# Turned rows copied between two other copies in local attention; table rows and sines made in the projection

## The edit

The projection gets three part buffers instead of two. The sines (ScalarE) move into its third chunk, the spreading of the table rows (GpSimd) ahead of the key loads, and the turns and copies of the table rows (TensorE, ScalarE) to its end; the heads lose them, with the waits that belonged to them. The clearing of the second pair of operands moves behind the constant forms and the angles. In local attention the copy of turned rows moves between the two copies of turned exponentials.

```diff
@@ -477,6 +477,7 @@
 
     CHUNKS = T // CH
     BATCHES = B - 1
+    SLOTS = 3
     Q, K, V = operands
     SCALE = float(HD) ** -0.5
     with s.ctx:
@@ -488,7 +489,7 @@
         XT = s.sb("XT", [P, 2, CH])
         F = {n: s.sb("f" + n, [P, 2, CH]) for n in "qk"}
         R = s.sb("R", [P, CH])
-        PT = {n: s.sb("pt" + n, [P, 2, 3, CH], BF16) for n in "qk"}
+        PT = {n: s.sb("pt" + n, [P, SLOTS, 3, CH], BF16) for n in "qk"}
         banks = kept.banks()
         pT = banks[0:2]
         pM = {n: banks[2 + 2 * k:4 + 2 * k] for k, n in enumerate("qkv")}
@@ -504,7 +505,7 @@
         made = {n: s.sem("made" + n) for n in "qkv"}
         taken = {n: s.sem("taken" + n) for n in "qkv"}
         split = {n: s.sem("split" + n) for n in "qk"}
-        stored = {n: s.sems("stored" + n) for n in "qk"}
+        stored = {n: s.sems("stored" + n, SLOTS) for n in "qk"}
         dve_step = s.sem("dve_step")
 
         with nc.Block() as block:
@@ -526,9 +527,9 @@
                     eng.dma_start(Q[0][first:first + n * HD, halves, b % GB, :], of_head).then_inc(signal, 16)
 
             def landed(eng, n, c):
-                for j in range(2):
-                    if c - (c - j) % 2 >= 0:
-                        eng.wait_ge(stored[n][j], 16 * ((c - (c - j) % 2) // 2 + 1))
+                for j in range(SLOTS):
+                    if c >= j:
+                        eng.wait_ge(stored[n][j], 16 * ((c - j) // SLOTS + 1))
 
             def last_chunk(eng, n, bands):
 
@@ -538,7 +539,7 @@
                     first = GROUP_ROWS * (GROUPS - 1) + band * HD
                     part = PART_PAIRS[band][0 if n == "q" else 1]
                     dst = Q[0][first:first + HD, j, GB - 1, :] if n == "q" else K[0][first:first + HD, GB - 1, j * CH:(j + 1) * CH]
-                    eng.dma_start(dst, PT[n][0:HD, j, part, :]).then_inc(first_in, 16)
+                    eng.dma_start(dst, PT[n][0:HD, c % SLOTS, part, :]).then_inc(first_in, 16)
 
             ALL = range(len(PART_PAIRS))
 
@@ -555,8 +556,8 @@
 
                     dst, place = (q_parts, c % 2 * B + c // 2) if n == "q" else (k_parts, c)
                     sp.wait_ge(split[n], c + 1)
-                    sp.dma_start(dst.rearrange("a p t -> p a t")[:, :, place * CH:(place + 1) * CH], PT[n][:, c % 2])\
-                        .then_inc(stored[n][c % 2], 16)
+                    sp.dma_start(dst.rearrange("a p t -> p a t")[:, :, place * CH:(place + 1) * CH], PT[n][:, c % SLOTS])\
+                        .then_inc(stored[n][c % SLOTS], 16)
 
                 kept.load_ident(sp, a)
                 load(0)
@@ -566,7 +567,7 @@
                     sp.dma_start(x_pad[:, 0, :], zeros_d).then_inc(zeroed, 16)
                 load(2)
                 load(3)
-                sp.wait_ge(cleared, 2)
+                sp.wait_ge(cleared, 1)
                 for c in range(CHUNKS - 1):
                     store("q", c)
                     store("k", c)
@@ -622,12 +623,18 @@
                     project(c)
                     if c + 2 < CHUNKS:
                         turn(c + 2)
+                pe.wait_ge(xt_ready, CHUNKS)
+                for half in range(2):
+                    for t in range(CT):
+                        kept.turn_row(pe, 0, half, t, pT[half])
                 pe.wait_ge(taken["v"], CHUNKS)
-                kept.turn_source(pe, pM["v"][1][:, 0:32])
+                for half in range(2):
+                    for t in range(CT):
+                        kept.turn_row(pe, 1, half, t, pM["v"][half])
                 for n in "qk":
                     pe.wait_ge(taken[n], CHUNKS)
-                pe.wait_ge(xt_ready, CHUNKS)
-                pe.wait_ge(cleared, 2)
+                pe.wait_ge(kept.rope_taken, 4)
+                kept.turn_source(pe, pM["v"][1][:, 0:32])
                 pe.wait_ge(group_in, 16 * 2 * len(RUNS) * GB)
                 for q in range(first.EARLY):
                     first.cross(pe, q)
@@ -656,21 +663,25 @@
                         act.wait_ge(made[n], c + 1)
                         if c > 1:
                             act.wait_ge(split[n], c - 1)
-                            act.wait_ge(stored[n][j], 16 * (c // 2))
+                        if c >= SLOTS:
+                            act.wait_ge(stored[n][c % SLOTS], 16 * (c // SLOTS))
                         nc.scalar.activation(F[n][:, j, :], pM[n][j][:, :], ACT.Identity, bias=b[:, :], scale=scale)
-                        nc.scalar.activation(PT[n][:, j, 0, :], pM[n][j][:, :], ACT.Identity, bias=b[:, :], scale=scale)\
+                        nc.scalar.activation(PT[n][:, c % SLOTS, 0, :], pM[n][j][:, :], ACT.Identity, bias=b[:, :], scale=scale)\
                             .then_inc(taken[n], 1)
                     act.wait_ge(made["v"], c + 1)
                     nc.scalar.copy(v_all[:, c * CT:(c + 1) * CT, :], pM["v"][j][:, :].rearrange("p (t d) -> p t d", t=CT))\
                         .then_inc(taken["v"], 1)
                     if c + 2 < CHUNKS:
                         take_turned(c + 2)
+                    if c == 2:
+                        kept.sines(act)
                 act.wait_ge(v_in, 16 * 2)
-                act.wait_ge(cleared, 2)
+                for n in range(4):
+                    kept.take_rows(act, n, n // 2, n % 2, (pT if n < 2 else pM["v"])[n % 2][:, :])
+                act.wait_ge(cleared, 1)
                 last_chunk(act, "q", ALL[3:])
                 last_chunk(act, "k", ALL[3:])
                 kept.take_source(act, pM["v"][1][:, 0:32])
-                kept.sines(act)
 
             @block.vector
             def _(dve):
@@ -681,9 +692,9 @@
                     j = c % 2
                     for n in "qk":
                         dve.wait_ge(taken[n], c + 1)
-                        if c > 1:
-                            dve.wait_ge(stored[n][j], 16 * (c // 2))
-                        parts = PT[n][:, j]
+                        if c >= SLOTS:
+                            dve.wait_ge(stored[n][c % SLOTS], 16 * (c // SLOTS))
+                        parts = PT[n][:, c % SLOTS]
                         st.then_wait(nc.vector.tensor_tensor(R[:, :], F[n][:, j, :], parts[:, 0, :], ALU.subtract))
                         st.then_wait(nc.vector.tensor_copy(parts[:, 1, :], R[:, :]))
                         nc.vector.tensor_tensor(parts[:, 2, :], R[:, :], parts[:, 1, :], ALU.subtract).then_inc(split[n], 1)
@@ -698,9 +709,9 @@
                     nc.gpsimd.memset(K[j][:, :, :], 1.0)
                     nc.gpsimd.memset(Q[j][:, :, :, :], 0.0).then_inc(cleared, 1)
                     if j == 0:
-                        pool.wait_ge(kept.dve_step, kept.FIRST_ANGLES)
-                kept.build_forms(pool)
-                pool.wait_ge(cleared, 2)
+                        kept.build_forms(pool)
+                        pool.wait_ge(kept.tables_ready, 1)
+                kept.spread_rows(pool)
                 for b in range(BATCHES):
                     landed(pool, "k", 2 * b + 1)
                     keys_of(pool, b, group_in if b < GB else batch_in)
@@ -709,7 +720,6 @@
                         queries_of(pool, b, group_in)
                 landed(pool, "k", CHUNKS - 2)
                 keys_of(pool, B - 1, batch_in, slice(0, CH))
-                kept.spread_rows(pool)
                 kept.finish_mixer(pool)
 
 
@@ -1192,23 +1202,13 @@
 
                 for q in range(first.EARLY, ROWS):
                     first.cross(pe, q)
-                    half, t = divmod(q - first.EARLY, CT)
-                    kept.turn_row(pe, 0, half, t, kept.banks()[6 + half])
                 pe.wait_ge(topped, first.ROWS - 1)
                 ahead = [(q, k) for q in range(AHEAD - ROWS) for k in range(2)]
                 for q, k in ahead[:RING]:
-                    if (q, k) == ahead[RING - 1]:
-                        pe.wait_ge(kept.rope_taken, 1)
                     cross(Unit(1), q, k)
-                pe.wait_ge(kept.rope_taken, 2)
                 turn_neg(Unit(0), 0)
-                for n, (q, k) in enumerate(ahead[RING:]):
+                for q, k in ahead[RING:]:
                     cross(Unit(1), q, k)
-                    if n < 2 * CT:
-                        kept.turn_row(pe, 1, n // CT, n % CT, pS[1][:, n // CT, :])
-
-                pe.wait_ge(kept.rope_taken, 4)
-                pe.wait_ge(kept.mix_taken, 1)
 
                 def unit(n, before, after, after2):
                     pe.wait_ge(neg_stored[n.z], NEGS * (n.h + 1))
@@ -1294,16 +1294,12 @@
                         if g == CLOSE_AT and not n.is_first() and after.exists():
                             take_out(before)
 
-                for half in range(2):
-                    kept.take_rows(act, half, 0, half, kept.banks()[6 + half])
                 take_neg(Unit(0))
                 act.wait_ge(neg_split[0], 1)
                 for r in range(MAX_ROWS):
                     row, part = GROUP_ROWS + BANDS + r, ROWS * r + GB * QT
```

(4 more changed lines are left out.)

## The computation

```python
# block 1
q, k, v = heads(x @ Wq + bq), heads(x @ Wk + bk), heads(x @ Wv + bv)
out = (softmax(q @ k.T / sqrt(8)) @ v) @ Wo + bo
# block 2, twice: one layer
qkv = shift_token(x) @ wqkv
q, k = rotary_xpos(l2norm(q) * qs, l2norm(k) * ksc)
o = softmax(mask(8 * q @ look_around(k).T)) @ look_around(v)
x = x + o @ wo
...
# block 3: rotary tables from theta
ang = arange(T)[:, None] * (theta / 220 * freqs_base())
cos, sin = cos(ang), sin(ang)
rot = stack([a * cos - b * sin, a * sin + b * cos], -1)
t = 1 + qk + 0.5 * qk * qk
attn = t / sum(t)
```

## The kernel as it stood

| | before |
|---|---|
| time, median of 3 | 1672.8 us (1669.83 to 1673.9) |
| profiled execution: time / span | 1672.56 us / 1670.2 us |
| TensorE matmul busy | 1545.9 us (93%) |
| VectorE busy | 1430.0 us (86%) |
| ScalarE busy | 1182.3 us (71%) |
| GpSimd busy | 797.4 us (48%) |
| mean granted TensorE clock | 0.974 of full speed |

### Its profile

How to read it: one execution, slowest core, us unless ns; L and a number is a source line. 1 busy time by engine, 2 the same in 40 slices (tenths; PEclk the granted TensorE clock), 3 DMA queues, 4 the chain that set the end, 5 groups by cost and what they waited for, 6 DMA issues and landing times. The chain is left out here.

```text
span 1670.2 us, 41149 instructions
## 1 busy us (share of the span) xinstructions
PE 1545.9 (93%) x15050; PEld 795.2 (48%) x15050; DVE 1430.0 (86%) x2982; ACT 1182.3 (71%) x2452; POOL 797.4 (48%) x614
## 2 busy tenths in 40 slices
PE   7799999999999999987999998999999989788897
PEld 4122223223322222244777676657767756444464
DVE  7899999999999999857999996779999978767665
ACT  6288888888888888865877886258888863457531
POOL 6412222222222213247888893378888954555311
PEclk9599999999999999998999999999999999899999
DMA  6214110000000000031223222322232222000001
GB/s 181 67 29 138 36 42 21 21 21 21 21 21 20 21 21 21 2 90 47 63 58 86 58 56 55 89 53 58 57 95 61 59 49 76 26 1 2 1 20 32
DMA packets 125226, 79.10 MB, mean 47 GB/s; under 512 B 51454, under 2 KB 111920, under 8 KB 124774
## 3 DMA queue, kind: packets, MB, share of 16 engines
q1 hardware_dynamic: 122758, 75.24, 17.3%
q10 hardware_dynamic: 1184, 0.71, 0.2%
q0 software_dynamic: 1088, 0.55, 0.1%
HBM read 42.65 MB, written 16.79 MB: 36 GB/s over the span
## 5 line engine op out<-in xcount | busy, mean ns | idle before, releaser
L1324 DVE TENSOR_REDUCE hd_top<-kept_pair 128x1 f32<-128x512 f32 x992 | 605.0, 680 | 26.6 <-PE kept_pair L1143 26.4
L1287 ACT ACTIVATE hd_E<-kept_pair 128x1024 f32<-128x1024 f32 x512 | 524.7, 1025 | 87.4 <-PE kept_pair L1162 66.2
L1179 PE MATMUL kept_pair<-hd_E,l_V 128*32 128x256 f32 x4096 | 327.6, 392 | 18.2 <-ACT hd_O L1262 18.0
L1143 PE MATMUL kept_pair<-l_K,l_Q 48*128 48x512 bf16 x992 | 326.0, 389 | 2.6
L1162 PE MATMUL kept_pair<-l_Q,l_K 50*128 50x512 bf16 x1024 | 310.2, 384 | 2.5 <-ACT hd_E L1287 1.5
L1090 POOL TENSOR_TENSOR hd_inv<-hd_OS,hd_minus 128x16 f32<-128x16 f32 x30 | 87.2, 2908 | 424.4 <-ACT hd_OS L1275 411.8
L2060 POOL TENSOR_TENSOR w_inv<-w_ss,w_mhalf 128x16 f32<-128x16 f32 x64 | 186.3, 2910 | 0.5 <-DVE w_ss L2133 0.5
L1954 ACT ACTIVATE kept_pair<-kept_pair,w_nb 128x128 f32<-128x128 f32 x512 | 178.4, 364 | 7.0 <-DVE w_nb L2146 5.2
L2049 POOL TENSOR_TENSOR w_C<-w_C,w_N 128x1024 f32<-128x1024 f32 x64 | 151.0, 2360 | 57.6 <-DVE w_N L2120 57.4
L1179 PEld LDWEIGHTS kept_pair<-hd_E,l_V 128*32 128x32 f32 x4096 | 81.8, 108 | 171.5 <-issue 124.8
L1162 PEld LDWEIGHTS kept_pair<-l_Q,l_K 50*128 50x128 bf16 x1024 | 58.9, 94 | 196.4 <-issue 183.2
(11 more groups left out here) (288 smaller groups left out, 2889.3 us busy)
## 6 DMA issues: line engine op xcount, KB each, us to landing
w_VA<-w_V SPq DMA_DIRECT2D x127, 128.0 KB, 2.3
l_Q<-q_parts SPq DMA_DIRECT2D x181, 32.0 KB
l_K<-k_parts SPq DMA_DIRECT2D x168, 32.0 KB
m<-early_rows SPq DMA_DIRECT2D x64, 64.0 KB, 1.7
f_H<-m SPq DMA_DIRECT2D x32, 128.0 KB, 2.9
f_X<-m SPq DMA_DIRECT2D x16, 256.0 KB, 3.1
q_parts<-pj_ptq SPq DMA_DIRECT2D x8, 384.0 KB, 3.1
k_parts<-pj_ptk SPq DMA_DIRECT2D x8, 384.0 KB, 3.4
```

The costliest lines, as they stand in the source:

```text
L1143: nc.tensor.matmul(px[:, :], Q[m.j][rows, m.z, b, t * P:(t + 1) * P], K[m.j][rows, b, k * 512:(k + 1) * 512], start=True, stop=True).then_ ...
L1179: last = nc.tensor.matmul(pO[VW * b:VW * b + VW, cols], V[n.j][:, b * NT + g, :], E[g % SLOTS][:, b, cols], start=(g == 0 and half == 0), ...
L1287: nc.scalar.activation(E[g % SLOTS][:, 2 * k:2 * k + 2, :], pS[k][:, :, :], ACT.Exp).then_inc(exped[k], 1)
L1324: nc.vector.tensor_reduce(top2[m.z][:, ROW_ORDER[q], k:k + 1], pX[slot][:, :], AX.X, ALU.max).then_inc(topped, 1)
```

## Measured

| | before | after |
|---|---|---|
| time, median | 1672.66 us (4 runs, 1669.83 to 1673.9) | 1657.9 us (4 runs, 1655.53 to 1659.54) |
| profiled execution: time / span | 1672.56 / 1670.2 us | 1659.54 / 1657.3 us |
| TensorE matmul busy | 1545.9 us (93%) | 1540.2 us (93%) |
| VectorE busy | 1430.0 us (86%) | 1432.3 us (86%) |
| ScalarE busy | 1182.3 us (71%) | 1189.4 us (72%) |

What follows compares the result with a forecast made beforehand. TensorE's stream was taken to close local attention's loop, with no engine quite full, and VectorE to pace the projection. Savings of 9.5 + 3.2 + 1 = 13.7 us, less 2 us for other waits, gave 1661 us, range 1655 to 1668.

Steps and rivals of the forecast that it cites:

- The gain of local attention: Local attention: rows' copy between the two exponentials' copies saves 0.16 us a tile, 9.5 us over about 60 undisturbed tiles.
- The loop: Local attention tile: TensorE's own stream closes the loop and gets the 0.16 us; ScalarE cannot start exponentials much sooner.
- The rival: Local attention: exponentials behind the maximum close the loop, tile gains nothing, projection loses 4 us more, 1677 us; slower: chance 0.04.
- The beginning of the heads: Start of the heads: 3.2 us gained, from row maxima and from the second turned rows with their copy waits.
- The first term: Start of the heads: eight row maxima take 9.14 us instead of 10.80 us without table rows turned between, 1.66 us back.
- The second, for the second set of turned rows and the waits for their copies: Start of the heads, ahead of the first scores: an estimated 1.5 us gained.
- The projection: Projection, where VectorE sets the pace: angle steps' saving against delayed casts, sines and row copies, net 1 us gained.
- the angle steps of block 3: Projection: the angle steps, no longer beside the memset, stop taking 1.86 us.
- the starving of VectorE by the sines on ScalarE: Projection, third chunk: sines (table load 1.28 us, about 1.3 us of small copies) can starve VectorE for an estimated 1.5 us.
- casts held up by memsets: Projection: later memsets delay a few casts instead of the angle steps; no separate size given.
- The four copies of table rows: Projection's end: four copies of 0.59 us precede the first maxima, counted within the net 1 us gain.
- the 2 us taken off for other waits: Whole kernel: 2 us deducted from the summed 13.7 us for what other waits swallow.

## Review

### Why the prediction was right in its result and wrong in one of its steps

The time was forecast at 1661 us with a range of 1655 to 1668 us, and 1657.9 us was measured.

**The main cause: the weighing products of local attention (the products with the values) no longer wait for a copy that stood last without need.** They wait for two copies of turned exponentials and one of turned rows from ScalarE. The rows' copy stood last though its data were ready first; between the two others it fits into ScalarE's wait. With this one line changed in the kernel before, the time was 1662.76 us instead of 1673.51 us (ratio 0.9932, interval 0.9909 to 0.9955). With all the rest of the change and the old order it was 1670.56 us (ratio 0.9983). So the order gives about three quarters of the gain by the times (10.75 of 14.8 us), and 10.0 of 12.9 us by the two traces.

**The gain of local attention, forecast at 0.16 us in each of about 60 tiles, 9.5 us.** The mechanism was right, and the sum came close, 10.0 us. An undisturbed tile gains more than forecast: it takes 7.92 us instead of 8.12 us, 0.20 us. TensorE's wait before the weighing fell by 0.17 us (0.93 to 0.76 us), and from the weighing's first weights to the next turns (904.46 to 905.54 us; before 903.14 to 904.25 us) another 0.03 us went. But fewer tiles gain: of the 61 intervals between the maxima of scores inside the two layers (without the first one, whose 1.88 us are a shift of the first maximum), 44 shrank by about 0.2 us or more and the others by next to nothing, on average 0.16 us. The two misses cancel.

**The loop.** The prediction said that TensorE's own stream closes the loop of a tile and not ScalarE's list. That ScalarE does not close it was shown by a spare copy of 0.30 us per tile, put where the rows' copy had stood: the period stayed at 7.92 us and the time was 1660.63 us. For TensorE the trace speaks: before, its products had a gap of 0.13 us ahead of the weighing, and in the changed kernel they leave none (8.00 us busy between 897 and 905 us, by ends that the profile models). The rival, in which the exponentials behind the maximum close the loop and the tile gains nothing, did not come true.

**The beginning of the heads, forecast 3.2 us, measured 5.2 us.** The first term was exact: the second half of the row maxima, with no table rows turned between its products, went from 10.80 to 9.14 us, 1.66 us. The second, for the second set of turned rows and the waits for their copies, was low, 3.5 us instead of an estimated 1.5 us: from the last of these maxima to ScalarE's table load for the exponentials it was 10.83 us (68.86 to 79.69 us) and is now 7.30 us (69.45 to 76.75 us). The granted clock there is 0.50, the lower of TensorE's two levels, in both kernels; at it a turned table row and the product beside it took 0.94 us a step (70.84 and 71.78 us are two starts), while the products without turns follow VectorE's maxima every 0.60 us, and the first scores had stood behind all eight such steps and the last rows' copy.

**The projection, forecast 1 us gained, measured 2.25 us lost: the step that failed.** VectorE's splits, the subtractions and casts that make the further bf16 parts, set the pace there. The prediction set the saving in the angle steps of block 3 against the starving of VectorE by the sines on ScalarE and against casts held up by memsets, and got the sign of the sum wrong. By the end of the last split the loss is between 1.1 and 3.2 us, over two traces of the old projection and three of the new one.
- VectorE did begin its splits sooner, at 12.52 us instead of 15.31 us. But GpSimd's clearing memsets, moved behind the angles, held one cast for 3.19 us instead of 0.51 us, and with a subtraction of 0.98 us instead of 0.69 us ahead of it that took all of the lead back: the second split ended at 19.44 us, before at 19.19 us. The prediction had named the delayed casts, without a price of their own.
- The sines starved VectorE by 1.87 us, close to the 1.5 us estimated, and the subtraction behind that took 1.40 us instead of 0.69 us beside GpSimd's spreading of the table rows (27.79 to 29.82 us), which the prediction had no term for.
- The four copies of table rows ahead of the first maxima, which the prediction also named, cost at most 0.79 us there, and that did not carry on: VectorE waited 1.37 us for the heads' products behind them.
- The third part buffer took ScalarE's waits for stores away, and VectorE gained nothing by it that shows in the trace; it was not tried alone. With the sines moved into a wait of ScalarE the last split still ended at 49.51 us, because VectorE then waited for the chain behind the loads of x (1.04 and 0.66 us). With the loads also put ahead of the stores these two waits went, and it ended at 44.80 us, in one run; 2.68 us of that difference are the held cast's, which may be the scatter of that run.

**The sum.** 10.0 us of local attention and 5.2 - 2.25 = 2.95 us ahead of the exponentials make 12.95 us, and 12.9 us reached the end of the traced span, so the 2 us taken off for other waits were not needed. The traced execution of the changed kernel is the slowest of its four; the medians differ by 14.8 us. That the forecast of 13.7 us before this deduction came so near is partly luck: the heads were 2.0 us too low and the projection 3.25 us too high.

On the held cast: the Trainium skill, page "SBUF — State Buffer", section "Who interferes with whom", says that a VectorE cast can take the port pair that it shares with GpSimd, that whoever issues first holds it for the whole instruction, and that a subtraction with two SBUF inputs contends with a GpSimd instruction that reads SBUF. The traces agree, and go further: behind the memset the cast took 3.19 us, through this memset and the next one; where it started at 15.13 us, 0.17 us ahead of the memset, it took 0.51 us and the memset 2.08 us instead of 1.80 us; and beside GpSimd's copy the subtraction took 1.40 us.

### What to carry to other kernels

When several copies release one consumer, put them in the order in which their data come, not by what they are for: here a copy of 0.27 us whose data were early held up TensorE's loop by 0.20 us a tile behind the copy that waits, and by nothing in front of it. When work moves into an earlier stage, ask what else in that stage is full: here 5.2 us came off the heads and 2.25 us were paid in the projection, by memsets beside casts and by sines in front of copies. And look for a load that stands behind stores in one queue: it ties its own arrival to the engine that it is to feed (two waits of 1.04 and 0.66 us here, gone when the loads went first).

### What the runs showed that had not been expected

- A VectorE cast of 0.43 us that started 0.64 us behind GpSimd's memset waited through that memset and the next one as well (14.88 to 18.43 us) and took 3.19 us. With a start 0.17 us ahead of the memset it took 0.51 us. A shift of well under a microsecond between two engines was worth 2.7 us. The four other traces with this order of memsets and casts all have the 3.19 us, with starts 0.64 us behind the memset; in the one that escaped VectorE's splits began at 12.21 us, against 12.52 us in the changed kernel.
- The first two maxima of local attention stand 9.22 to 9.30 us apart in the kernel before and with either half of the change alone, and 7.34 us apart with both. The second stands 700.53 us behind the exponentials' table load before and 699.55 us after, so this is no gain of 1.88 us. Why the first one shifts stays open.
- ScalarE had room for 0.30 us more per tile at once, directly in front of exponentials that start right behind the copies ahead of them: 61 spare copies moved neither the period of 7.92 us nor the time beyond its scatter (1660.63 us against 1657.9 us of the changed kernel, whose runs reach 1659.54 us; those with the spare copy begin at 1655.95 us).
